# A two-layer graph kernel on one core: the last sign tile of every unit moves from VectorE to ScalarE

## Chip, cores and metric

The kernel runs on one core of a Trainium2 chip. The metric is the device time of one execution in microseconds; lower is better. Before the change it was run three times, with a median of 908.36 us (906.13 to 909.27).

## What is computed

`x` is 8192 x 64 in float32, `adj` an 8192 x 8192 matrix of 0 and 1 in int32 with about one in 512 set. Two graph layers, each behind a layer norm and with a residual:

```python
h = relu(layernorm(x))
Wh = h @ W
e = (Wh @ a1)[:, None] + (Wh @ a2)[None, :]
e = leaky_relu(e, 0.2)
att = softmax(where(adj > 0, e, -9e15), axis=1)
x = x + elu(att @ Wh)

h = relu(layernorm(x))
agg = einsum('ji,jd->id', adj, h)
out = x + relu(agg @ U.T / adj.sum(axis=0)[:, None])
```

## The kernel before, in words

A leaky ReLU has two branches, so exp(e) of an edge is a product of a factor of its row (s) and one of its column (t), with one pair of factors where s + t is positive and another where it is negative. The kernel therefore needs no exponential per edge. It needs, for every edge, on which side of zero s + t lies, and then multiplies two masks (adjacency and positive, adjacency and negative) with two tables `V` of Wh times the column factor.

The adjacency is read once from HBM. Each ring load (line 214, issued by GpSimd) brings 512 rows by 2048 columns, cast to 8 bit, into one of 12 slots of `adj_ring`. Work goes by **units** of 512 rows by 512 columns: 16 units make a **stage** (512 rows), and 16 stages make 256 units. For unit u:

- TensorE transposes the adjacency tiles into PSUM (`transposes`, line 846), one unit ahead.
- The signs of s + t are made as four int8 tiles of 128 x 512 in `G` (three buffers, `GB`). ScalarE makes three of them in `below` (line 713, function Sign with t as bias); VectorE makes the fourth in its own `below` (line 529, a comparison with the negated t in `ntcol`), two units ahead.
- VectorE makes the two masks (`masks`, lines 538 and 542): transposed adjacency AND sign, then that XOR the adjacency.
- TensorE multiplies the masks with `V` (`attend`, line 865, 32 products per unit) into four PSUM banks that add up over a stage.
- From unit 28 to 235 TensorE also adds the neighbour sums of the second layer (`sums`, line 887) for the unit 28 earlier, and VectorE adds each to SBUF (`add`, line 551). Units 16 to 27 and 236 to 255 have none; the remaining sums follow after unit 255.

At the turn of a stage ScalarE copies the attention output out of PSUM ahead of its signs for the stage's unit 2 (`scaled`, line 724, eight copies). GpSimd and VectorE normalise it; ScalarE takes part ahead of unit 5 (a Relu at line 732 and an Exp at 734) and ahead of unit 8 (a Relu at 737). The `post` functions on ScalarE, VectorE and GpSimd are those steps.

Every engine runs its instructions in the written order and waits at semaphores. So ScalarE's signs stand behind its copies and Relus, and VectorE's masks stand behind whatever comes before them. The counters: `g_ready` counts units whose ScalarE signs are done, `g_last` those of VectorE, `m2_ready` the first mask instruction of each unit, `m1_ready` the second. A sign buffer is free again when the first mask instruction of the unit three before is done.

The first units also build `V`: VectorE and GpSimd multiply Wh with the column factors (`v_part`, `v_product`, lines 589 to 591 and 252), ScalarE casts the high parts (`v_high`, lines 698 and 700), VectorE and GpSimd make the low parts (`v_low`, lines 599, 260 and 263). GpSimd then clears the accumulator of the sums with a memset (line 281), and VectorE makes a column for the mean of Wh (line 628) after unit 9's masks, which TensorE needs right behind unit 9's products.

Of the kernel before, what the change touches and what calls it, by code (L numbers as in the profile page):

```python
# [5 lines left out]
P = 128  # L6
N = 8192
D = 64
NB = N // P
B = 4  # L10
ROWS = B * P
NS = NB // B
UNIT = 512
US = N // UNIT
# [3 lines left out]
NU = NS * US  # L18
# [4 lines left out]
S_PARTS = ((512, 2048), (2048, 5120), (5120, 8192))  # L23
WORDS = UNIT // 2
PAIRS = UNIT // 256
GB = 3
# [16 lines left out]
F32 = mybir.dt.float32  # L43
# [6 lines left out]
ALU = mybir.AluOpType  # L50
# [4 lines left out]
def build(nc, x, adj, W, a, U, x1_dram, s_dram, out):  # L55
    with ExitStack() as ctx:
        signals = {}

        def sb(name, shape, dt):
            return ctx.enter_context(nc.sbuf_tensor(name, shape, dt))  # L60

        def sem(name):

            if name not in signals:
                signals[name] = ctx.enter_context(nc.semaphore(name))
            return signals[name]
# [3 lines left out]
        srow = sb("s_rows", [P, N], F32)  # L70
        V = sb("V", [P, NB, 2 * VP], F16)
        acc = sb("sums", [P, NB, HW], F32)
        G = sb("below", [P, GB, PAIRS, ROWS, 2], I8)
# [6 lines left out]
        p3 = att[:, :, 0, 0:D]  # L80
        small = sb("small", [P, 8, B], F32)
        tcol = sb("t_column", [P, NB], F32)
        ntcol = sb("neg_t_column", [P, NB], F32)
        alpha = sb("alpha", [P, NB], F32)
        beta = sb("beta", [P, NB], F32)
        ident = sb("ident", [P, P], BF16)
# [45 lines left out]
        pTw = [psT[:, i, :].bitcast(U16) for i in range(2)]  # L132
        words = ring[:].bitcast(BF16)

        g_ready, g_last, t_ready = sem("g_ready"), sem("g_last"), sem("t_ready")
        m1_ready, m2_ready = sem("m1_ready"), sem("m2_ready")
        l1_done, att_ready = sem("l1_done"), sem("att_ready")
        l2_done, added = sem("l2_done"), sem("added")
# [2 lines left out]
        def after(eng, signal, count):  # L141

            if count > 0:
                eng.wait_ge(signal, count)
# [252 lines left out]
        def _(dve):  # L397
            def need(name, count=1):
                dve.wait_ge(sem(name), count)
# [103 lines left out]
            need("i_ps_T")  # L503
            dve.tensor_scalar(neg_T2, psL[:, 1, 0:1], -SLOPE, None, ALU.mult).then_inc(sem("i_neg_T"), 1)
            dve.tensor_scalar(neg_T, psL[:, 1, 0:1], -1.0, None, ALU.mult).then_inc(sem("i_neg_T"), 1)
            dve.tensor_scalar(ntcol[:], tcol[:], -1.0, None, ALU.mult).then_inc(sem("i_neg_t"), 1)
            dve.tensor_copy(t_max, psL[:, 1, 0:1]).then_inc(sem("i_tmax"), 1)

            def row_factors():

                need("i_tmax")
                need("i_s")
                dve.tensor_scalar(z, s0, t_max, 1.0 - SLOPE, ALU.add, ALU.mult).then_inc(sem("i_z"), 1)
                need("i_z")
                dve.tensor_scalar(alpha[:], z, 0.0, None, ALU.min).then_inc(sem("i_z_alpha"), 1)
                dve.tensor_scalar(beta[:], z, -1.0, 0.0, ALU.mult, ALU.min).then_inc(sem("i_z_beta"), 1)

            def below(u):

                for k, (lo, hi) in enumerate(S_PARTS):  # L520
                    if u == lo // ROWS * US:
                        need(f"s_landed{k}", 16)
                if u == 0:
                    need("i_neg_t")
                    need("s_first")
                after(dve, m2_ready, u - GB + 1)
                rows = slice(u // US * ROWS, (u // US + 1) * ROWS)
                tile = 2 * PAIRS * (u % US) + 2 * PAIRS - 1
                dve.tensor_scalar(G[:, u % GB, PAIRS - 1, :, 1], srow[:, rows], ntcol[:, tile:tile + 1], -1.0,  # L529
                                  ALU.is_lt, ALU.mult).then_inc(g_last, 1)  # L530

            def masks(u):

                dve.wait_ge(t_ready, u + 1)
                dve.wait_ge(g_ready, u + 1)
                dve.wait_ge(g_last, u + 1)
                after(dve, l1_done, B * (u - 1))
                dve.tensor_tensor(M[:, u % 2, 1, :], pTw[u % 2],  # L538
                                  G[:, u % GB].rearrange("p q i l -> p (q i l)").bitcast(U16),
                                  ALU.bitwise_and).then_inc(m2_ready, 1)  # L540
                dve.wait_ge(m2_ready, u + 1)
                dve.tensor_tensor(M[:, u % 2, 0, :], pTw[u % 2], M[:, u % 2, 1, :],  # L542
                                  ALU.bitwise_xor).then_inc(m1_ready, 1)

            def add(v):

                ct = 2 * GT * (v % US)
                dve.wait_ge(l2_done, 2 * v + 2)
                after(dve, added, 2 * (v - US) + 2)
                held = acc[:, ct:ct + 2 * GT, :].rearrange("p (i t) w -> p i (t w)", i=2)  # L550
                dve.tensor_tensor(held, held, pair(v)[:, :, 0:GW], ALU.add).then_inc(added, 2)  # L551
# [31 lines left out]
            def v_part(c):  # L583

                tiles, buf = slice(UT * c, UT * c + UT), vt[c % 2]
                if c >= 2:
                    need("v_lo1", c - 1)
                    need("v_lo2", c - 1)
                dve.tensor_scalar(buf[:, 1, :, D], e2[:, tiles], VMAX, None, ALU.mult).then_inc(sem("v_te2"), 1)  # L589
                dve.tensor_scalar(buf[:, 0, :, D], e1[:, tiles], VMAX * LOW, None, ALU.mult).then_inc(sem("v_t1"), 1)  # L590
                dve.tensor_tensor(buf[:, 0, :, 0:D], Wh[:, tiles, 0:D], columns(ev1, tiles.start, tiles.stop, D),  # L591
                                  ALU.mult).then_inc(sem("v_t1"), 1)

            def v_low(c):

                tiles = slice(UT * c, UT * c + UT)
                need("v_hi1", c + 1)
                need("v_t1", 2 * c + 2)
                dve.scalar_tensor_tensor(out=V[:, tiles, DX:VW], in0=V[:, tiles, 0:DX], scalar=-LOW,  # L599
                                         in1=vt[c % 2][:, 0], op0=ALU.mult, op1=ALU.add).then_inc(sem("v_lo1"), 1)  # L600

            v_part(0)
            below(0)
            below(1)
            v_part(1)
            v_low(0)
            masks(0)
            for u in range(NU):
                if u == LAG + 1:
                    need("i_sums")  # L610
                if LAG < u <= HELD + LAG:
                    add(u - LAG - 1)
                if u + 2 < NU:
                    below(u + 2)
                if u + 2 < NV:
                    v_part(u + 2)
                if u + 1 < NV:
                    v_low(u + 1)
                if u == 1:
                    row_factors()  # L620
                if u + 1 < NU:
                    masks(u + 1)
                if u >= US:
                    post(u // US - 1, u % US)
                if u == 8:

                    need("i_ps_col", NB // 8)
                    dve.tensor_scalar(mean_col, ones[0:D, :], psL[0:D, 0, 0:1], 1 / N, ALU.mult,
                                      ALU.mult).then_inc(sem("i_mean_col"), 1)
                if u == 10:  # L630
                    need("i_ps_mean")
                    dve.tensor_scalar(meanW[:], psL[:, 0, 0:D], g_inv, 1.0, ALU.mult,
                                      ALU.mult).then_inc(sem("i_mean_Wh"), 1)
# [28 lines left out]
        def _(act):  # L662
# [13 lines left out]
            for g in range(8):  # L676
# [6 lines left out]
                if 1 <= g < 5:  # L683
                    q, bl = g - 1, slice(16 * (g - 1), 16 * (g - 1) + 16)
# [21 lines left out]
            def below(u):  # L706

                rows = slice(u // US * ROWS, (u // US + 1) * ROWS)
                after(act, m2_ready, u - GB + 1)
                for q in range(PAIRS):  # L710
                    for l in range(2 - q // (PAIRS - 1)):
                        tile = 2 * PAIRS * (u % US) + 2 * q + l
                        last = act.activation(G[:, u % GB, q, :, l], srow[:, rows], ACT.Sign,  # L713
                                              bias=tcol[:, tile:tile + 1])
                last.then_inc(g_ready, 1)
# [23 lines left out]
            for u in range(NU):  # L739
                for k, (lo, hi) in enumerate(S_PARTS):  # L740
                    if u == lo // ROWS * US:
                        need(f"s_landed{k}", 16)
                if u >= US and u % US == 2:
                    scaled(u // US - 1)
                if u >= US + 2:
                    post((u - 2) // US - 1, (u - 2) % US)
                below(u)
                if u < NV:
                    v_high(u)
                if u == 2:  # L750
                    need("i_z_alpha")
                    act.activation(alpha[:], alpha[:], ACT.Exp).then_inc(sem("i_alpha"), 1)
                    need("i_z_beta")
                    act.activation(beta[:], beta[:], ACT.Exp).then_inc(sem("i_beta"), 1)
# [195 lines left out]
```

## Time and profile before

| | us |
|---|---|
| median of 3 runs | 908.36 |
| lowest, highest | 906.13, 909.27 |
| the profiled execution, its own time | 909.89 |
| its span, first to last instruction | 907.9 |
| TensorE products busy | 865.9 |
| VectorE busy | 723.8 |
| ScalarE busy | 561.0 |
| GpSimd busy | 321.3 |

The profile is of one execution. Times in it count from the start of its span. In the rows PE is TensorE's products, DVE VectorE, ACT ScalarE and POOL GpSimd; L529 is line 529 of the kernel. A timeline row gives the start, the duration, the engine and line, the operation, what it writes and reads, and how many instructions the row merges; in square brackets stands how long the engine was idle before it, and what ended that.

### The profile page before, as it was taken

How to read it: one execution, taken by the hardware profiler on the slowest of the kernel's cores; microseconds unless marked ns; L12 is line 12 of the kernel's file. 1: busy time of each engine (PE TensorE's matmuls, PEld its weight loads, DVE VectorE, ACT ScalarE, POOL GpSimd, SP SyncE). 2: the span in 40 equal slices, each digit the busy share in tenths (PEclk: the TensorE clock that was granted, in tenths of full speed). 3: DMA queues.
4: the chain of work that ended last, by engine and by line, in shares of the span. 5: the costliest groups of instructions: out<-in, count | busy, mean ns of one | idle time of the engine just before them, and what ended most of it. 6: DMA issues, size and time to landing. Idle time of an engine off the chain costs nothing.

```text
span 907.9 us, 33404 instructions
## 1 busy us (share of the span) xinstructions
PE 865.9 (95%) x14676; PEld 855.1 (94%) x14676; DVE 723.8 (80%) x1258; ACT 561.0 (62%) x994; POOL 321.3 (35%) x593
## 2 busy tenths in 40 slices
PE   5687999999999999999999999999999999999997
PEld 5577999999999999999999999999999999999986
DVE  6897778888787887888787887888787887877676
ACT  4574886657666676657666676657666675777101
POOL 3563334224132424224132424224132434332323
PEclk9688999999999999999999999999999999999999
DMA  7999999796997979796997979796997979770133
GB/s 139 147 200 109 105 109 99 76 105 74 101 100 77 96 78 100 75 105 76 98 102 76 95 78 98 77 106 78 97 102 75 97 77 99 75 82 12 43 71 83
DMA packets 52017, 83.76 MB, mean 92 GB/s; under 512 B 10464, under 2 KB 18720, under 8 KB 51616
## 3 DMA queue, kind: packets, MB, share of 16 engines
q0 software_dynamic: 33792, 67.11, 75.3%
q1 hardware_dynamic: 16880, 13.47, 5.1%
q8 instruction: 115, 1.88, 0.8%
q10 hardware_dynamic: 1200, 1.05, 0.4%
q14 instruction: 30, 0.25, 0.1%
HBM read 278.73 MB, written 4.23 MB: 312 GB/s over the span
## 4 chain that ended last, share of the span: by engine, by line
PE 81%; DVE 9%; issue 3%; ACT 2%; POOL 1%; DVEq 0%; POOLq 0%; ACTq 0%
PE psA L865 45%; PE psL L887 22%; PE psT L846 10%; DVE below L529 3%; PE psA L887 2%; DVE masks L538 2%; DVE masks L542 2%; ACT below L713 2%; DVE V L599 1%; PE psA L926 1%; POOL p L299 0%; DVE sums L551 0%; PE psT L917 0%; DVE adj_ring L589 0%; DVE adj_ring L591 0%
## 5 line engine op out<-in xcount | busy, mean ns | idle before, releaser
L713 ACT ACTIVATE below<-s_rows,t_column 128x512 int8<-128x512 f32 x768 | 484.6, 719 | 81.1 <-DVE masks L538 81.1
L865 PE MATMUL psA<-V,masks 128*128 128x130 f16 x8192 | 512.3, 221 | 20.4 <-DVE masks L542 20.3
L865 PEld LDWEIGHTS psA<-V,masks 128*128 128x128 fp8e4 x8192 | 479.7, 99 | 24.1 <-issue 15.1
L551 DVE TENSOR_TENSOR sums<-sums,psL 128x516 f32<-128x516 f32 x232 | 160.5, 692 | 127.2 <-PE psL L887 117.9
L887 PE MATMUL psL<-h,adj_ring 128*128 128x129 f16 x3712 | 248.4, 220 | 1.2 <-issue 1.0
L887 PEld LDWEIGHTS psL<-h,adj_ring 128*128 128x128 fp8e4 x3712 | 219.6, 98 | 2.2 <-issue 1.6
L538 DVE TENSOR_TENSOR masks<-psT,below 128x1024 uint16<-128x1024 uint16 x256 | 174.9, 683 | 20.7 <-PE psT L846 15.1
L542 DVE TENSOR_TENSOR masks<-psT,masks 128x1024 uint16<-128x1024 uint16 x256 | 177.0, 691 | 8.9
L529 DVE TENSOR_SCALAR below<-s_rows,neg_t_column 128x512 int8<-128x512 f32 x256 | 160.8, 629 | 0.0
L846 PE MATMUL psT<-ident,adj_ring 128*128 128x128 bf16 x2048 | 157.6, 220 | 0.0
L214 POOL DMA_DIRECT2D adj_ring<-adj x64 | 52.0, 813 | 263.9 <-PE psL L887 242.5
L846 PEld LDWEIGHTS psT<-ident,adj_ring 128*128 128x128 bf16 x2048 | 126.4, 99 | 0.3
L299 POOL TENSOR_TENSOR small<-small 128x4 f32<-128x4 f32 x144 | 33.0, 229 | 86.7 <-DVE small L406 76.5
L724 ACT ACTIVATE att<-psA,alpha 128x130 f32<-128x130 f32 x64 | 24.5, 383 | 55.6 <-PE psA L865 55.6
L732 ACT ACTIVATE p<-p 128x256 f32<-128x256 f32 x16 | 6.7, 418 | 72.1 <-POOL p L299 72.1
L737 ACT ACTIVATE p<-p 128x256 f32<-128x256 f32 x16 | 6.7, 418 | 64.0 <-POOL p L299 64.0
L299 POOL TENSOR_TENSOR att<-att 128x520 f32<-128x520 f32 (+1 forms) x32 | 28.3, 884 | 34.1 <-ACT att L724 32.6
L299 POOL TENSOR_TENSOR p<-p,small 128x256 f32<-128x256 f32 x32 | 22.2, 693 | 48.8 <-DVE small L558 48.8
L299 POOL TENSOR_TENSOR p<-xb,small 128x256 f32<-128x256 f32 x16 | 10.0, 627 | 70.4 <-DVE small L563 70.4
L299 POOL TENSOR_TENSOR p<-p 128x256 f32<-128x256 f32 x32 | 24.7, 773 | 10.7 <-ACT p L732 9.5
L765 ACT ACTIVATE adj_ring<-psT 128x512 f32<-128x512 f32 x8 | 4.8, 597 | 38.1 <-PE psT L917 38.1
L887 PE MATMUL psA<-h,adj_ring 128*128 128x129 f16 x384 | 25.8, 220 | 0.1
(131 smaller groups left out, 422.6 us busy)
## 6 DMA issues: line engine op xcount, KB each, us to landing
adj_ring<-adj POOLq DMA_DIRECT2D x64, 1024.0 KB, 14.7
s_rows<-s_dram SPq DMA_DIRECT2D x2, 1536.0 KB, 18.9
xb<-x SPq DMA_DIRECT2D x16, 128.0 KB, 7.5
x_dram<-xb SPq DMA_DIRECT2D x16, 128.0 KB, 2.4
out<-adj_ring SPq DMA_DIRECT2D x8, 256.0 KB, 2.6
adj_ring<-x SPq DMA_DIRECT2D x2, 512.0 KB, 5.9
adj_ring<-x ACTq DMA_DIRECT2D x2, 512.0 KB, 6.4
s_rows<-s_dram SPq DMA_DIRECT2D x1, 768.0 KB, 9.3
```

Of the source, the lines that this page charges most:

```text
L214: pool.dma_start(ring[:, slot * N:(slot + 1) * N].rearrange("p (b j) -> p b j", b=B), adj.rearrange("(s p b) j -> s p b j", p=P, b=B)[s, : ...
L299: pool.tensor_tensor(out_, in0, in1, op).then_inc(sem(name), 1)
L529: dve.tensor_scalar(G[:, u % GB, PAIRS - 1, :, 1], srow[:, rows], ntcol[:, tile:tile + 1], -1.0, ALU.is_lt, ALU.mult).then_inc(g_last, 1)
L538: dve.tensor_tensor(M[:, u % 2, 1, :], pTw[u % 2], G[:, u % GB].rearrange("p q i l -> p (q i l)").bitcast(U16), ALU.bitwise_and).then_inc( ...
L542: dve.tensor_tensor(M[:, u % 2, 0, :], pTw[u % 2], M[:, u % 2, 1, :], ALU.bitwise_xor).then_inc(m1_ready, 1)
L551: dve.tensor_tensor(held, held, pair(v)[:, :, 0:GW], ALU.add).then_inc(added, 2)
L599: dve.scalar_tensor_tensor(out=V[:, tiles, DX:VW], in0=V[:, tiles, 0:DX], scalar=-LOW, in1=vt[c % 2][:, 0], op0=ALU.mult, op1=ALU.add).the ...
L713: last = act.activation(G[:, u % GB, q, :, l], srow[:, rows], ACT.Sign, bias=tcol[:, tile:tile + 1])
L724: act.activation(att[:, b, k, :], psA[:, b, VW * k:VW * k + VW], ACT.Copy, scale=factor[:, n:n + 1]).then_inc(att_ready, 1)
L846: last = pe.transpose(pT[u % 2][:, q * ROWS + b * P:q * ROWS + b * P + P], words[:, start:start + WORDS - PAIRS + 1:PAIRS], ident[:])
L865: last = pe.matmul(psA[:, b, VW * k:VW * k + VW], mask[:, q, b * P:b * P + P, l], V[:, tile, VP * k:VP * k + VW], start=(c == 0 and q == 0 ...
L887: last = pe.matmul(sum_bank(v, i)[:, HW * t:HW * t + HW], ring[:, start:start + P], h2[:, s % 3, b, 0:HW], start=(t == 0 and b == 0), stop ...
```

## The change

ScalarE makes all four sign tiles of each unit. VectorE's `below` goes, with the negated copy of t and the counter `g_last`; `masks` then waits for `g_ready` alone. The instruction count is 256 signs and one small copy fewer on VectorE, and 256 signs more on ScalarE.

```diff
-        ntcol = sb("neg_t_column", [P, NB], F32)
...
-        g_ready, g_last, t_ready = sem("g_ready"), sem("g_last"), sem("t_ready")
+        g_ready, t_ready = sem("g_ready"), sem("t_ready")
...
-            dve.tensor_scalar(ntcol[:], tcol[:], -1.0, None, ALU.mult).then_inc(sem("i_neg_t"), 1)
...
-            def below(u):
-
-                for k, (lo, hi) in enumerate(S_PARTS):
-                    if u == lo // ROWS * US:
-                        need(f"s_landed{k}", 16)
-                if u == 0:
-                    need("i_neg_t")
-                    need("s_first")
-                after(dve, m2_ready, u - GB + 1)
-                rows = slice(u // US * ROWS, (u // US + 1) * ROWS)
-                tile = 2 * PAIRS * (u % US) + 2 * PAIRS - 1
-                dve.tensor_scalar(G[:, u % GB, PAIRS - 1, :, 1], srow[:, rows], ntcol[:, tile:tile + 1], -1.0,
-                                  ALU.is_lt, ALU.mult).then_inc(g_last, 1)
...
-                dve.wait_ge(g_last, u + 1)
...
             v_part(0)
-            below(0)
-            below(1)
             v_part(1)
...
-                if u + 2 < NU:
-                    below(u + 2)
...
                 for q in range(PAIRS):
-                    for l in range(2 - q // (PAIRS - 1)):
+                    for l in range(2):
                         tile = 2 * PAIRS * (u % US) + 2 * q + l
                         last = act.activation(G[:, u % GB, q, :, l], srow[:, rows], ACT.Sign,
                                               bias=tcol[:, tile:tile + 1])
```

The order on VectorE around units 8 to 10, before: line 529 is the sign, 538 and 542 are the masks, 628 the mean column.

```order
L538 TENSOR_TENSOR masks<-psT,below 128x1024
L542 TENSOR_TENSOR masks<-psT,masks 128x1024
L529 TENSOR_SCALAR below<-s_rows,neg_t_column 128x512
L538 TENSOR_TENSOR masks<-psT,below 128x1024
L542 TENSOR_TENSOR masks<-psT,masks 128x1024
L628 TENSOR_SCALAR adj_ring<-adj_ring,psL 64x128
L529 TENSOR_SCALAR below<-s_rows,neg_t_column 128x512
L538 TENSOR_TENSOR masks<-psT,below 128x1024
```

The same place with the change; the lines are 17 lower there for the masks (521, 525) and 21 for the mean column (607).

```order
L521 TENSOR_TENSOR masks<-psT,below 128x1024
L525 TENSOR_TENSOR masks<-psT,masks 128x1024
L521 TENSOR_TENSOR masks<-psT,below 128x1024
L525 TENSOR_TENSOR masks<-psT,masks 128x1024
L607 TENSOR_SCALAR adj_ring<-adj_ring,psL 64x128
L521 TENSOR_TENSOR masks<-psT,below 128x1024
```

The masks of unit 9 now follow those of unit 8 directly, and the mean column is the first other instruction behind them.

The order on ScalarE at a turn of a stage, before (after the last copy of the attention output; 713 are the signs, 732 and 734 the Relu and Exp, 737 the second Relu):

```order
L724 ACTIVATE att<-psA,beta 128x130
L713 ACTIVATE below<-s_rows,t_column 128x512 x9
L732 ACTIVATE p<-p 128x256
L734 ACTIVATE att<-p 128x4x64
L713 ACTIVATE below<-s_rows,t_column 128x512 x9
L737 ACTIVATE p<-p 128x256
L713 ACTIVATE below<-s_rows,t_column 128x512 x30
```

With the change (the lines are 21 lower):

```order
L703 ACTIVATE att<-psA,beta 128x130
L692 ACTIVATE below<-s_rows,t_column 128x512 x12
L711 ACTIVATE p<-p 128x256
L713 ACTIVATE att<-p 128x4x64
L692 ACTIVATE below<-s_rows,t_column 128x512 x12
L716 ACTIVATE p<-p 128x256
L692 ACTIVATE below<-s_rows,t_column 128x512 x40
```

Three units' signs between two of these steps are now twelve instructions instead of nine, ten units' are forty instead of thirty.

## Rows read from the trace of the kernel before

**Rows 1.** The page, busy time of each engine over the span, share, instructions.

```profile
PE 865.9 (95%) x14676; PEld 855.1 (94%) x14676; DVE 723.8 (80%) x1258; ACT 561.0 (62%) x994; POOL 321.3 (35%) x593
```

**Rows 2.** The page, groups: busy us, mean ns of one, idle before and its releaser.

```profile
L713 ACT ACTIVATE below<-s_rows,t_column 128x512 int8<-128x512 f32 x768 | 484.6, 719 | 81.1 <-DVE masks L538 81.1
L865 PE MATMUL psA<-V,masks 128*128 128x130 f16 x8192 | 512.3, 221 | 20.4 <-DVE masks L542 20.3
...
L529 DVE TENSOR_SCALAR below<-s_rows,neg_t_column 128x512 int8<-128x512 f32 x256 | 160.8, 629 | 0.0
```

**Rows 3.** Timeline of VectorE, GpSimd and TensorE, units 8 to 10.

```profile
74.78 7.91 DVE L529 TENSOR_SCALAR below<-s_rows,neg_t_column 128x512 int8<-128x512 f32 x1
75.41 7.00 POOL L281 MEMSET sums<- 128x8256 f32 x1
...
76.64 1.98 PE L865 MATMUL psA<-V,masks 128*128 128x130 f16 x32
...
82.61 0.67 DVE L538 TENSOR_TENSOR masks<-psT,below 128x1024 uint16<-128x1024 uint16 x1
...
83.93 0.27 DVE L628 TENSOR_SCALAR adj_ring<-adj_ring,psL 64x128 f32<-64x128 f32 x1
...
84.16 3.62 PE L865 MATMUL psA<-V,masks 128*128 128x130 f16 x32 [5.09 <-DVE masks L542]
...
89.06 1.98 PE L865 MATMUL psA<-V,masks 128*128 128x130 f16 x32
```

**Rows 4.** The instructions of line 538: shortest, median and longest duration in ns.

```profile
L538 DVE TENSOR_TENSOR masks<-psT,below x256: 671/684/693, 37.4 to 838.4; 128x1024 uint16<-128x1024 uint16 x128
```

**Rows 5.** Timeline of TensorE, ScalarE and VectorE, units 15 to 28.

```profile
100.36 1.98 PE L865 MATMUL psA<-V,masks 128*128 128x130 f16 x32
...
103.05 5.64 ACT L713 ACTIVATE below<-s_rows,t_column 128x512 int8<-128x512 f32 x9
...
107.34 0.69 DVE L538 TENSOR_TENSOR masks<-psT,below 128x1024 uint16<-128x1024 uint16 x1 [0.38 <-PE psT L846]
...
109.72 0.42 ACT L732 ACTIVATE p<-p 128x256 f32<-128x256 f32 x1 [1.03 <-POOL p L299]
...
110.50 5.61 ACT L713 ACTIVATE below<-s_rows,t_column 128x512 int8<-128x512 f32 x9
...
114.36 0.69 DVE L538 TENSOR_TENSOR masks<-psT,below 128x1024 uint16<-128x1024 uint16 x1
...
117.89 0.42 ACT L737 ACTIVATE p<-p 128x256 f32<-128x256 f32 x1 [1.79 <-POOL p L299]
118.22 16.65 ACT L713 ACTIVATE below<-s_rows,t_column 128x512 int8<-128x512 f32 x27
...
130.77 1.98 PE L865 MATMUL psA<-V,masks 128*128 128x130 f16 x32
```

**Rows 6.** Timeline at stage turns with sums: the first, and around the last.

```profile
147.12 1.99 PE L865 MATMUL psA<-V,masks 128*128 128x130 f16 x32 [0.35 <-DVE masks L542]
...
757.71 1.98 PE L865 MATMUL psA<-V,masks 128*128 128x130 f16 x32
...
758.49 1.53 DVE L529 TENSOR_SCALAR below<-s_rows,neg_t_column 128x512 int8<-128x512 f32 x1
758.60 1.12 POOL L299 TENSOR_TENSOR att<-att 128x520 f32<-128x520 f32 x1
...
761.39 1.99 PE L865 MATMUL psA<-V,masks 128*128 128x130 f16 x32 [0.35 <-DVE masks L542]
```

**Rows 7.** Timeline of TensorE and ScalarE, units 236 to 255.

```profile
796.24 1.98 PE L865 MATMUL psA<-V,masks 128*128 128x130 f16 x32
...
803.24 1.98 PE L865 MATMUL psA<-V,masks 128*128 128x130 f16 x32
...
805.99 5.65 ACT L713 ACTIVATE below<-s_rows,t_column 128x512 int8<-128x512 f32 x9
...
838.16 3.79 PE L865 MATMUL psA<-V,masks 128*128 128x130 f16 x64
```

## The prediction

> **What bounds the kernel now.** I read the busy times first. TensorE is busy 866 of 908 us; VectorE, with all its sign work, 724; ScalarE 561 [rows 1]. The groups come next: ScalarE makes 768 sign tiles in 484.6 us, VectorE 256 in 160.8, and TensorE idles only 20.4 us ahead of the attention products, nearly all of it waiting for masks [rows 2]. So the kernel runs at TensorE's pace, and a change can win only at the few places where TensorE waits for masks. It loses wherever ScalarE, which gets the moved work, becomes slower than TensorE's pace. Both have to be looked for stage by stage, which the timeline does. I write P(u) for the start of unit u's 32 attention products, and S(u) for ScalarE's first sign of unit u.
>
> TensorE's pace has two values. Without neighbour sums a unit takes (100.36 - 89.06) / 5 = 2.26 us [rows 3, 5]: units 9 to 28, and 236 to 255 at the end. With them, units 29 to 235, sixteen units take 51.19 us (147.12 to 761.39 is twelve stages), one of them 3.68 (757.71 to 761.39) [rows 6], so the other fifteen (51.19 - 3.68) / 15 = 3.167.
>
> **What a sign costs where.** On ScalarE 27 signs in a row take 16.65 us [rows 5]; with 0.72 for the last one [rows 2] the spacing is (16.65 - 0.72) / 26 = 0.613. Three signs are 1.84 us per unit, four are 2.45. That is above 2.26 and below 3.167: in the two stretches without sums ScalarE becomes the slower engine, in the long one it does not. The total says the same: 561 + 256 x 0.613 = 718 us busy of 908.
>
> The Trainium skill (ScalarE: Activation LUTs, Rules for kernel authors) sends cheap elementwise work such as max to VectorE, not to ScalarE. It speaks against this change; the rows agree on the price of one sign, 0.629 us mean on VectorE with its waits against 0.719 on ScalarE [rows 2], but they charge it only where ScalarE sets the pace.
>
> **Part 1: the start, units 0 to 10.** At 74.78 VectorE's sign for unit 10 is held for 7.91 us, until GpSimd's memset of the sums (75.41, 7.00 us) ends; the masks of unit 9 stand behind it and start at 82.61; P(9) comes 1.55 later at 84.16, after 5.09 us of idle TensorE and at half pace (3.62 us instead of 1.98) [rows 3]. The sign goes. Next on VectorE are the masks of unit 9, then line 628 (the mean column), which is of the sign's kind: a tensor_scalar from SBUF to SBUF. I take it that the masks pass and line 628 is held until the memset ends, so that the masks of unit 10 start where those of unit 9 did and P(10) stands at 84.16 instead of 89.06: **-4.9 us**.
>
> Why the masks pass: over the whole run their first instruction took 671 to 693 ns in all 256 cases [rows 4], with GpSimd busy 35% of the time [rows 1], while the sign's mean is 629 ns [rows 2] with one of 7.91 us. No row shows masks beside a memset, so the bounds are 0 (they wait, as the sign did) and -4.9. The Trainium skill (SBUF — State Buffer, Who interferes with whom) says that a VectorE instruction with at most one SBUF input, outside the two-port modes, does not contend with GpSimd, and that a two-port one blocks for the other's whole instruction. By it the term is -4.9; by the held sign taken for all of VectorE it is 0.
>
> This needs TensorE ready by 84.16. Let d be the shift of P(8), now 76.64 [rows 3]. Up to there ScalarE's fourth sign stands ahead of the casts of V in each unit; four units of it before the casts of unit 3 make at most 4 x 0.613 = 2.5 us later. VectorE loses six signs, at most 6 x 0.629 = 3.8 us earlier. But VectorE's next instructions there (V's own products) meet the same GpSimd instructions, so most of the freed time turns into the next wait. I take d = +1.5, nearer the upper end. P(9) is then 76.64 + 2.26 + 1.5 = 80.4 and ends at 82.2. The mean product and the transposes of unit 11 follow the mean column at 82.6 by about 1.3 (87.78 to 89.06 now [rows 3]), 83.9. Any d from about 0 to 2.2 gives the same P(10); 2.5 makes it 84.5 (-4.6). With d below 0 TensorE idles over 2 us and the product may fall to half pace, 1.6 more: -3.3.
>
> **Part 2: units 15 to 28, no sums.** P(15) is 5 steps after P(10) in both kernels, since ScalarE is still ahead by its three buffers. ScalarE then copies the attention output (S(18) at 103.05, 2.69 after P(15) [rows 5]). Counted from S(18): S(19) 2.45, its last sign done 2.56 after S(19) (3 x 0.613 + 0.72), masks of 19 at 5.0. From those masks to the Relu of line 732 the chain over VectorE and GpSimd takes 2.38 (107.34 to 109.72): 7.4. Relu and Exp hold the signs 0.78 (109.72 to 110.50): S(21) 8.2, S(22) 10.6, masks of 22 at 13.2. From masks to the Relu of line 737 3.53 (114.36 to 117.89): 16.7, 0.33 for it: S(24) 17.05, S(28) 26.85. From S to P of a unit takes 2.56 + 1.55 = 4.1, so P(28) is 31.0 after S(18) and 33.6 after P(15), against 30.4 now (100.36 to 130.77) [rows 5]: **+3.2 us**.
>
> **Part 3: units 29 to 235.** Once a stage VectorE's sign is held (1.53 us at 758.49) while GpSimd works on the last stage's attention (758.60); masks and P follow late, 3.68 in place of 3.167 [rows 6]. Without the sign the masks stand there, which I take to pass. The first such P is at 147.12, the last at 761.39, 51.19 apart, so 13 of them [rows 6]: 13 x 0.513 = **-6.7 us**. ScalarE per stage: 64 x 0.613 + 2.69 for the copies with their wait + 0.78 + 0.33 = 43.0 of 50.7 us, so no pace is lost, if its waits in order fit (the third rival). Bounds: 0 (something else is held there) and -6.7.
>
> **Part 4: units 236 to 255, no sums.** The pattern of part 2, once more and longer. P(239) is 3 x 2.26 = 6.8 after P(236); S(242) is 2.75 later (803.24 to 805.99 [rows 7]); S(248) 17.05 and S(255) 34.2 after that; P(255) 4.1 more: 47.9 in all. Now: 838.16 + 1.81 (the row holds two units) - 796.24 = 43.7 [rows 7]. **+4.1 us**. Everything behind P(255) moves with it.
>
> Not on the path: the negated copy of t, one small VectorE instruction beside other work; VectorE's freed time elsewhere, since TensorE waits for nothing but masks ahead of its products [rows 2], and so for no ring load.
>
> **Sum.** -4.9 + 3.2 - 6.7 + 4.1 = -4.3. The profiled execution took 909.89, span 907.9, so 905.6 on its own clock; it lies 1.5 above the median of the runs, 908.36. As a median: **904.1 us**. With part 1 at -3.3 and a spacing of 0.631 (484.6 / 768, [rows 2]; 23 units x 4 x 0.018 = 1.7 more) it is 907.4; with shorter waits for the Relus some 902.5.
>
> **Rivals.**
> - *The mean column gets ahead of the memset.* It must start before 74.78, where the sign was already held. It would come at about 76.64 + 0.2 + 1.3 + d = 78.1 + d, so d below -3.4. For: bound -3.8. Against: GpSimd's instructions stay. Then P(10) is about 77.7, part 1 is -11.4, and the time 897.6.
> - *The masks wait for the memset too.* Part 1 is 0: P(9) stays at 84.16, the rest as above: 909.0, no change. For: the one row that shows VectorE beside the memset is a wait. Against: [rows 4].
> - *ScalarE paces the long stretch: slower.* Place: the Relu of line 737 ahead of the eighth unit of each stage. Counting from the product of the stage before, P(-1): the masks of the stage's unit 6 come after 6 steps, 19.0, plus at most 0.8 (757.71 to 758.49, [rows 6]), 19.8; the Relu 3.53 later; S of unit 8 at 23.7. TensorE needs it by 9 x 3.167 - 4.1 = 24.4. It decides from 0.7 us of extra delay on; a chain 1.5 us longer costs 0.8 x 13 = 10.4: 914.5. For: four signs per unit leave ScalarE less to catch up with. Against: the chain through VectorE should become shorter. The skill's rule above leads the same way.
> - *The place at the stage turn stays late*, held by something else: part 3 is 0, 910.8. Against: the row names the sign and nothing else.
>
> **How the numbers follow.** Forecast 0.55 (its own range 902.5 to 907.4), mean column first 0.08, masks held 0.15, ScalarE's pace 0.13, stage turn 0.09. About 0.3% (2.7 us) is what a measurement here can tell from no change. Faster by more: four fifths of the forecast and the first rival, 0.53. Slower: the third rival and most of the fourth, 0.20. Within: 0.27. The range, 900 to 911, leaves out the first rival and most of the third.
>
> **What would show it.** Right: no VectorE instruction of 7 us but the mean column; P(10) near 84; units 18 to 28 and 242 to 255 at 2.45 us with TensorE waiting for masks and masks for ScalarE; stages of 50.7 us in between. Wrong: a mask instruction beyond 0.7 us beside GpSimd; TensorE waiting for masks inside units 29 to 235; P(8) after 79.

## The result, and the profile after

The changed kernel takes **906.54 us** (median of 20 runs, 905.44 to 907.69) against 908.77 for the kernel before (20 runs beside them, 905.45 to 910.35): a ratio of 0.9978, with an interval of 0.9971 to 0.9986. It is faster by 2.2 us of the medians, half of the 4.3 forecast. The profiled execution took 906.53, span 904.4.

The page of the changed kernel, busy times and three groups (busy us, mean ns of one, idle before and its releaser):

```profile
PE 865.3 (96%) x14676; PEld 853.4 (94%) x14676; DVE 595.1 (66%) x1001; ACT 711.4 (79%) x1250; POOL 305.9 (34%) x593
...
L692 ACT ACTIVATE below<-s_rows,t_column 128x512 int8<-128x512 f32 x1024 | 635.5, 725 | 7.4 <-DVE masks L521 7.4
L844 PE MATMUL psA<-V,masks 128*128 128x130 f16 x8192 | 510.7, 221 | 12.9 <-DVE masks L525 12.6
...
L521 DVE TENSOR_TENSOR masks<-psT,below 128x1024 uint16<-128x1024 uint16 x256 | 181.1, 707 | 42.8 <-ACT below L692 23.3
```

Beside [rows 1, 2]: ScalarE went from 561 to 711 us busy (718 were forecast), VectorE from 724 to 595. ScalarE hardly waits for a free buffer any more (81.1 us before, 7.4 now); instead the masks wait 23.3 us for ScalarE. TensorE's idle time ahead of the attention products fell from 20.4 to 12.9.

The timeline of the changed kernel at the start, all engines (units 5 to 11):

```profile
59.89 1.11 DVE L582 SCALAR_TENSOR_TENSOR V<-V,adj_ring 128x520 f16<-128x520 f16 x1
...
60.92 0.68 DVE L521 TENSOR_TENSOR masks<-psT,below 128x1024 uint16<-128x1024 uint16 x1
...
73.48 1.98 PE L844 MATMUL psA<-V,masks 128*128 128x130 f16 x32
...
74.48 0.75 POOL L213 DMA_DIRECT2D adj_ring<-adj  x1 [6.57 <-issue]
75.02 7.28 DVE L607 TENSOR_SCALAR adj_ring<-adj_ring,psL 64x128 f32<-64x128 f32 x1
75.22 7.00 POOL L280 MEMSET sums<- 128x8256 f32 x1
...
75.94 6.36 DVE L521 TENSOR_TENSOR masks<-psT,below 128x1024 uint16<-128x1024 uint16 x1
...
82.35 0.43 PE L882 MATMUL psL<-identf,adj_ring 64*128 64x64 f32 x2 [4.63 <-DVE adj_ring L607]
...
83.55 3.21 PE L844 MATMUL psA<-V,masks 128*128 128x130 f16 x32
...
87.03 1.98 PE L844 MATMUL psA<-V,masks 128*128 128x130 f16 x32
```

P(8) is the row at 73.48, P(10) that at 83.55, P(11) that at 87.03; the last stood at 91.32 before (its row stands with the account of part 1). The mean column (line 607) is held 7.28 us beside the memset, as the sign was in [rows 3]. The masks of unit 10 (75.94) look held too: they end with the mean column, at 82.30. TensorE idles 4.63 us, and P(10) then runs at half pace, 3.21 us; the granted clock was 0.83 over 80 to 90, a mean of its two levels.

The timeline of ScalarE and TensorE, units 18 to 28 and 246 to 255:

```profile
98.76 7.49 ACT L692 ACTIVATE below<-s_rows,t_column 128x512 int8<-128x512 f32 x12
...
111.06 1.99 PE L844 MATMUL psA<-V,masks 128*128 128x130 f16 x32 [0.81 <-DVE masks L525]
...
115.41 0.42 ACT L716 ACTIVATE p<-p 128x256 f32<-128x256 f32 x1 [1.00 <-POOL p L298]
...
119.85 1.99 PE L844 MATMUL psA<-V,masks 128*128 128x130 f16 x32 [1.44 <-DVE masks L525]
122.30 1.99 PE L844 MATMUL psA<-V,masks 128*128 128x130 f16 x32
...
129.66 1.99 PE L844 MATMUL psA<-V,masks 128*128 128x130 f16 x32
...
814.85 19.72 ACT L692 ACTIVATE below<-s_rows,t_column 128x512 int8<-128x512 f32 x32
...
836.13 1.99 PE L844 MATMUL psA<-V,masks 128*128 128x130 f16 x32 [0.47 <-DVE masks L525]
```

Units step by 2.45 us (119.85 to 122.30) and TensorE waits for masks after each of ScalarE's two breaks. The long stretch between, busy time by stretch (PE, PEld, DVE, ACT, POOL, granted clock, DMA share, GB/s):

```profile
300.00:450.00 150.00, 150.00 (x2656) 150.00 (x2654) 97.87 (x164) 126.38 (x223) 46.12 (x99) 1.00 0.88 90
```

TensorE is busy 150.00 of 150 us, where the kernel before shows 148.95 in the same stretch. Over the whole of P(28) to P(236) it is busy 658.68 of 658.68 us, before 660.92 of 665.47: 4.55 us of idle time and 2.24 us of busy time are gone, and with them the late places at the stage turns of [rows 6]. ScalarE is busy 126.4 of 150 in the stretch shown, so it paces nothing.

| stretch | before | after | measured | forecast |
|---|---|---|---|---|
| start, P(15) | 100.36 | 96.08 | -4.28 | -4.9 |
| units 15 to 28 | 30.41 | 33.58 | +3.17 | +3.2 |
| units 28 to 236 | 665.47 | 658.68 | -6.79 | -6.7 |
| units 236 to 255 | 43.73 | 47.79 | +4.06 | +4.1 |
| behind P(255) | 67.93 | 68.27 | +0.34 | 0 |
| span | 907.9 | 904.4 | -3.5 | -4.3 |

So between the two profiled executions three of the four terms hold within 0.1 us, the start is 0.6 short, and 0.3 is lost behind P(255). But the medians moved by 2.2, not by 3.5. The kernel before does not have one time: of 37 runs of it, 10 took 904.1 to 906.4 and 27 took 907.7 to 910.8, with none between. Its profiled execution (909.89) is one of the upper ones. The experiments ask what the two groups are, and whether the parts add up.

### The profile page after: what moved, and what is told of

It reads as the page before. It is cut to its first block, busy times and chain, and to the rows that moved or that the text cites. A ratio compares the mean times of both kernels' runs of the same rounds, so it can differ in the third digit from the quotient of the medians.

```text
span 904.4 us, 33145 instructions
## 1 busy us (share of the span) xinstructions
PE 865.3 (96%) x14676; PEld 853.4 (94%) x14676; DVE 595.1 (66%) x1001; ACT 711.4 (79%) x1250; POOL 305.9 (34%) x593
## 4 chain that ended last, share of the span: by engine, by line
PE 83%; ACT 7%; DVE 4%; issue 2%; POOL 0%; POOLq 0%; DVEq 0%; ACTq 0%
PE psA L844 45%; PE psL L866 23%; PE psT L825 11%; ACT below L692 5%; PE psA L866 2%; DVE masks L521 1%; DVE adj_ring L607 1%; ACT att L703 1%; DVE V L582 1%; PE psA L905 1%; DVE masks L525 0%; DVE sums L534 0%; PE psT L896 0%; DVE adj_ring L572 0%; POOL p L298 0%
## 5 line engine op out<-in xcount | busy, mean ns | idle before, releaser
L692 ACT ACTIVATE below<-s_rows,t_column 128x512 int8<-128x512 f32 x1024 | 635.5, 725 | 7.4 <-DVE masks L521 7.4
L844 PE MATMUL psA<-V,masks 128*128 128x130 f16 x8192 | 510.7, 221 | 12.9 <-DVE masks L525 12.6
L521 DVE TENSOR_TENSOR masks<-psT,below 128x1024 uint16<-128x1024 uint16 x256 | 181.1, 707 | 42.8 <-ACT below L692 23.3
L825 PEld LDWEIGHTS psT<-ident,adj_ring 128*128 128x128 bf16 x2048 | 126.4, 99 | 0.2
L298 POOL TENSOR_TENSOR small<-small 128x4 f32<-128x4 f32 x144 | 29.0, 201 | 88.3 <-DVE small L405 78.1
L298 POOL TENSOR_TENSOR p<-p,small 128x256 f32<-128x256 f32 x32 | 19.7, 614 | 42.7 <-DVE small L541 42.7
L298 POOL TENSOR_TENSOR p<-p 128x256 f32<-128x256 f32 x32 | 21.6, 674 | 10.7 <-ACT p L711 9.5
L703 ACT ACTIVATE att<-psA,beta 128x130 f32<-128x130 f32 x64 | 24.7, 386 | 0.0
```

What stands on the lines that cost most here:

```text
L298: pool.tensor_tensor(out_, in0, in1, op).then_inc(sem(name), 1)
L521: dve.tensor_tensor(M[:, u % 2, 1, :], pTw[u % 2], G[:, u % GB].rearrange("p q i l -> p (q i l)").bitcast(U16), ALU.bitwise_and).then_inc( ...
L703: act.activation(att[:, b, k, :], psA[:, b, VW * k:VW * k + VW], ACT.Copy, scale=factor[:, n:n + 1]).then_inc(att_ready, 1)
L825: last = pe.transpose(pT[u % 2][:, q * ROWS + b * P:q * ROWS + b * P + P], words[:, start:start + WORDS - PAIRS + 1:PAIRS], ident[:])
L844: last = pe.matmul(psA[:, b, VW * k:VW * k + VW], mask[:, q, b * P:b * P + P, l], V[:, tile, VP * k:VP * k + VW], start=(c == 0 and q == 0 ...
```

## Experiments

All ran beside the kernel before; the first four share 17 runs of it, median 909.01.

**1. The kernel before, with the sign ahead of the memset.** GpSimd's memset of the sums is made to wait until VectorE's sign for unit 10 is done. Nothing else changes.

```diff
             pool.wait_ge(sem("i_sumsq"), 4)
+            pool.wait_ge(g_last, 11)
             pool.memset(acc[:], 0.0).then_inc(sem("i_sums"), 1)
```

> The kernel before, with one more wait: GpSimd's memset starts only after VectorE's sign for unit 10 is done. Theory 'start race': executions of the kernel before differ by whether that sign gets in ahead of the ring load and the memset (20 runs lie in two groups, 4 from 905.4 to 906.4 and 16 from 908.1 to 910.4; the profiled one, 909.9, shows the sign at 74.78 held by a load issued just before it). Then this kernel always takes the good side: median 905.0 to 907.0, highest run below 908, the mean column held by the memset instead of the sign, first product of unit 10 near 84. Rival 'spread elsewhere': the two groups come from another place; then the median stays at 908.5 to 909.2 and both groups are there.

Measured: 905.85 (12 runs, 904.49 to 908.53), ratio 0.9981 (0.9965 to 0.9997); the ratio is not that of the two medians, since the median of the kernel before lies in its upper group. The median is as expected. In the profile the mean column is held instead of the sign (4.27 us), and P(11) stands at 87.72 in place of 91.32; P(10), expected near 84, comes at 85.47. The bound of 908 was missed by one run (908.53), and 4 of the 12 took 907.2 to 908.5, at a mean granted clock of 0.981 to 0.982 where the other eight had 0.985 to 0.988. With one wait, and without moving a single sign to ScalarE, the kernel before is as fast as the changed one.

**2. The changed kernel, with the memset behind the mean column.**

```diff
             pool.wait_ge(sem("i_sumsq"), 4)
+            pool.wait_ge(sem("i_mean_col"), 1)
             pool.memset(acc[:], 0.0).then_inc(sem("i_sums"), 1)
```

> The changed kernel, with the memset waiting until the mean column is made (75.02 to 82.30 it was held there). Theory 'start race': nothing is held, unit 10's products start near 78.0 instead of 83.55 and at full pace, unit 11's near 80.3 instead of 87.03: 6 to 7 us less than the changed kernel, 899.5 to 900.5. Rival 'spread elsewhere', or a start that is bound by the ring loads: less than 1 us, 905.5 to 906.5.

Measured: 899.71 (6 runs, 899.23 to 901.31), ratio 0.991 (0.9888 to 0.9931), as expected. Its timeline at the start, all engines:

```profile
75.42 0.27 DVE L608 TENSOR_SCALAR adj_ring<-adj_ring,psL 64x128 f32<-64x128 f32 x1
75.82 6.99 POOL L281 MEMSET sums<- 128x8256 f32 x1 [0.17 <-DVE adj_ring L608]
...
76.35 0.69 DVE L522 TENSOR_TENSOR masks<-psT,below 128x1024 uint16<-128x1024 uint16 x1 [0.65 <-PE psT L826]
...
78.88 1.98 PE L845 MATMUL psA<-V,masks 128*128 128x130 f16 x32
79.08 0.69 DVE L522 TENSOR_TENSOR masks<-psT,below 128x1024 uint16<-128x1024 uint16 x1 [1.31 <-PE psT L826]
...
81.14 1.98 PE L845 MATMUL psA<-V,masks 128*128 128x130 f16 x32
81.34 0.69 DVE L522 TENSOR_TENSOR masks<-psT,below 128x1024 uint16<-128x1024 uint16 x1 [0.65 <-PE psT L826]
```

Three mask instructions run in 0.69 us each in the middle of the memset (75.82 to 82.81). So the 6.36 us of the mask instruction in the changed kernel were its place in the queue behind the held mean column, not a hold of its own. With the mean column free, P(10) is at 78.88 instead of 83.55, at full pace, and P(11) at 81.14 instead of 87.03.

**3. ScalarE makes all four signs, except in the stretches without sums behind unit 15.** VectorE keeps the fourth sign in units 16 to 28 and from 236 on; the masks' wait counts only VectorE's own signs. The edit is to the kernel before.

```diff
+        def by_dve(u):
+            return 16 <= u <= 28 or u >= HELD + LAG
...
-                for k, (lo, hi) in enumerate(S_PARTS):
-                    if u == lo // ROWS * US:
+                if not by_dve(u):
+                    return
...
-                dve.wait_ge(g_last, u + 1)
+                after(dve, g_last, sum(by_dve(w) for w in range(u + 1)))
...
-                    for l in range(2 - q // (PAIRS - 1)):
+                    for l in range(2 - (q == PAIRS - 1 and by_dve(u))):
```

> ScalarE makes all four signs of a unit except in units 16 to 28 and 236 to 255, where VectorE makes the fourth as before. Theory 'ScalarE paces where there are no sums': parts 2 and 4 of the prediction (+3.2 and +4.1) go away and the 6.8 us of the stages stay: 906.5 - 7.2 = 899.3, between 898.5 and 900.5. Rival 'the last stretch and units 16 to 28 are late for another reason' (VectorE's waits on ScalarE's Relu chain): at most half of it, 903 or more.

Measured: 899.17 (6 runs, 898.25 to 899.69), ratio 0.99 (0.9879 to 0.9921), as expected. TensorE's timeline, units 28, 236 and 254:

```profile
126.80 1.98 PE L868 MATMUL psA<-V,masks 128*128 128x130 f16 x32
...
785.46 1.98 PE L868 MATMUL psA<-V,masks 128*128 128x130 f16 x32
...
827.40 3.79 PE L868 MATMUL psA<-V,masks 128*128 128x130 f16 x64
```

From P(28) to P(236) it takes 658.66, as in the changed kernel (658.68): part 3 is kept. From P(236) to P(255) it takes 827.40 + 1.81 - 785.46 = 43.75, as in the kernel before (43.73): part 4 is not paid. The time is 7.4 below the changed kernel; the forecast's parts 2 and 4 together were 7.3.

**4. Both edits, of experiments 2 and 3.**

> Both edits. If the two causes are separate they add up: 906.5 - 7.2 - 6.5 = 892.8, between 891.5 and 894.5. If one hides the other (ring loads land too late for the earlier units, or VectorE's signs are held again) it stays above 896.

Measured: **892.9** (6 runs, 891.46 to 894.01), ratio 0.983 (0.9806 to 0.9853), as expected. The memset's place is worth 6.8 us on the changed kernel (906.54 to 899.71) and 6.3 here (899.17 to 892.9), so the two add up. This version beats both kernels.

**5 to 8. The kernel before, unchanged, four more profiles,** one execution each.

> The kernel before, unchanged: another profiled execution. 37 runs of it so far lie in two groups, 10 below 906.4 and 27 from 907.7 to 910.8. Theory 'start race': where this execution is of the lower group, VectorE's sign for unit 10 has run in under 1 us before GpSimd's memset starts, the masks of unit 9 pass, and unit 11's first product stands 3 to 4 us earlier than 91.32; where it is of the upper group, the sign is held 5 us or more and unit 11 stands within 1 us of 91.3. From unit 11 on all executions take the same time within 0.7 us. Rival 'spread elsewhere': unit 11 stands at the same place in both groups, and the difference arises later.

> As before_look1: start race, unit 11's first product decides the execution's time (91.3 in the upper group, 87 to 88.5 in the lower); rival, it does not.

> As before_look1: start race, unit 11's first product decides the execution's time (91.3 in the upper group, 87 to 88.5 in the lower); rival, it does not.

> As before_look1: start race, unit 11's first product decides the execution's time (91.3 in the upper group, 87 to 88.5 in the lower); rival, it does not.

The profile that the prediction was made from stands in the first line, these four below it:

| execution | sign of unit 10: start, took | load issue | P(8) | P(10) | P(11) | P(254) | span |
|---|---|---|---|---|---|---|---|
| first | 74.78, 7.91 | 74.67 | 76.64 | 89.06 | 91.32 | 838.16 | 907.9 |
| second | 77.05, 5.65 | 74.68 | 78.91 | 88.38 | 90.64 | 837.45 | 907.0 |
| third | 77.16, 5.75 | 74.88 | 79.01 | 88.51 | 90.77 | 837.59 | 906.2 |
| fourth | 75.69, 6.92 | 74.58 | 77.54 | 89.07 | 91.60 | 838.42 | 908.0 |
| fifth | 74.77, 0.48 | 75.23 | 76.62 | 84.78 | 87.04 | 833.86 | 902.4 |

The timeline of the fifth profile, all engines:

```profile
74.77 0.48 DVE L529 TENSOR_SCALAR below<-s_rows,neg_t_column 128x512 int8<-128x512 f32 x1
75.23 0.75 POOL L214 DMA_DIRECT2D adj_ring<-adj  x1 [6.16 <-issue]
75.97 7.00 POOL L281 MEMSET sums<- 128x8256 f32 x1
...
78.16 4.90 DVE L628 TENSOR_SCALAR adj_ring<-adj_ring,psL 64x128 f32<-64x128 f32 x1
...
84.78 1.97 PE L865 MATMUL psA<-V,masks 128*128 128x130 f16 x32 [0.69 <-DVE masks L542]
...
87.04 1.98 PE L865 MATMUL psA<-V,masks 128*128 128x130 f16 x32
```

and of the second, the same view:

```profile
74.68 0.75 POOL L214 DMA_DIRECT2D adj_ring<-adj  x1 [5.96 <-issue]
75.42 7.00 POOL L281 MEMSET sums<- 128x8256 f32 x1
75.72 0.69 DVE L538 TENSOR_TENSOR masks<-psT,below 128x1024 uint16<-128x1024 uint16 x1 [2.94 <-PE psT L846]
76.44 0.69 DVE L542 TENSOR_TENSOR masks<-psT,masks 128x1024 uint16<-128x1024 uint16 x1
77.05 5.65 DVE L529 TENSOR_SCALAR below<-s_rows,neg_t_column 128x512 int8<-128x512 f32 x1
...
90.64 1.98 PE L865 MATMUL psA<-V,masks 128*128 128x130 f16 x32
```

In the fifth profile the sign began 0.46 us ahead of GpSimd's load issue, took 0.48, and the unit passed; in the other four the load issue came first and the sign was held to the memset's end. The execution of the fifth took 904.48, one of the lower group; the others took 908.22 to 910.17, of the upper. (Two single runs beside these and the next profiles, 904.38 and 905.43, are of the lower group too.) The second profile shows both kinds of instruction under one memset: the two masks of unit 8 pass in 0.69 us each, and the sign behind them is held for 5.65.

From P(11) to P(254) all five take 746.81 to 746.84, so nothing in between differs. From P(11) to the end they differ by 1.2 us (815.4 to 816.6), not by the 0.7 expected. That lies behind P(254): in the first, second and fourth profile TensorE idles 0.85 to 0.97 us once, at 868 to 869, waiting for nothing that the profile shows; in the other two it does not. The theory stands: whether the sign starts ahead of the load issue, which in the first line it misses by 0.11 us and in the next three by 1.11 to 2.37, is worth 3.6 to 4.6 us of P(11).

**9 and 10. The changed kernel, two more profiles.**

> The changed kernel once more, one profile. Theory (at the start the changed kernel has one course only: its mean column comes after GpSimd's load issue and is held, the masks of unit 10 behind it): mean column held for over 4 us, P(11) between 86 and 89, time 905 to 908. From P(11) to P(254) 743 to 746 us less whatever the idle adds: with the profile of the changed kernel at 87.03 and 836.13 for P(255), 749.1 from P(11) to P(255) within 0.3. Rival (it has a fast course too, with the mean column under 1 us): P(11) at or below 83 and time near 899.

> As for the other look at the changed kernel: mean column held for over 4 us, P(11) 86 to 89, P(11) to P(255) 749.1 within 0.3, time 905 to 908; rival: mean column under 1 us, P(11) at or below 83, time near 899.

Measured: 905.87 and 905.44. The mean column starts at 76.80 and 76.75, 2.1 us behind the load issue, and is held 5.72 and 5.70; P(11) is at 87.29 and 87.21, and P(255) 749.07 and 749.05 later. The changed kernel shows one course in all three profiles.

**11 and 12. The kernel of experiment 1, two more profiles.**

> The kernel before with the memset behind the sign for unit 10, one profile more. 4 of its 12 timed executions were at 907.2 to 908.5 with a mean clock of 0.981 to 0.982, and none of those has a profile. Theory (the sign runs in under 1 us in all; the slower ones lose it earlier, as two looks at the kernel before did, whose P(8) came at 78.9 to 79.0 after half pace in units 6 and 7): P(8) near 79 where the clock is 0.981, near 76.6 to 78 where it is 0.985 or more, and P(11) follows P(8) by 9.8 to 10.2 in both. Rival (the memset still holds something in the slower ones): the sign or the masks of unit 9 held over 2 us, or P(11) more than 10.5 behind P(8).

> As for the other look with the memset behind the sign: P(8) near 79 at a clock of 0.981, 76.6 to 78 at 0.985 or more, P(11) 9.8 to 10.2 behind P(8); rival: the sign or the masks of unit 9 held over 2 us, or P(11) more than 10.5 behind P(8).

Measured: 906.59 and 905.05, clock 0.986 and 0.990. In the second, P(8) 77.79 and P(11) 87.58, 9.79 behind, at the edge of what was expected. The first missed it: P(8) came at 75.02, and P(11) at 87.93, 12.91 behind, which is more than the rival's 10.5. Its timeline, all engines:

```profile
73.17 0.48 DVE L530 TENSOR_SCALAR below<-s_rows,neg_t_column 128x512 int8<-128x512 f32 x1
...
75.27 7.00 POOL L282 MEMSET sums<- 128x8256 f32 x1
...
76.56 5.79 DVE L629 TENSOR_SCALAR adj_ring<-adj_ring,psL 64x128 f32<-64x128 f32 x1
76.76 5.87 DVE L530 TENSOR_SCALAR below<-s_rows,neg_t_column 128x512 int8<-128x512 f32 x1
...
84.08 3.56 PE L866 MATMUL psA<-V,masks 128*128 128x130 f16 x32 [0.69 <-DVE masks L543]
...
87.93 1.98 PE L866 MATMUL psA<-V,masks 128*128 128x130 f16 x32
```

The sign that the memset waits for (73.17) was free; what waits is the mean column, and the next sign beside it. So an early P(8) gains nothing: the mean column is bound to the memset's end (82.2 to 83.7), and P(11) comes at 87.0 to 87.9 in all eight profiles (of four kernels, that of experiment 3 among them) in which it, and not the sign ahead of it, is what the memset holds, with P(8) anywhere from 73.5 to 77.9. Neither profile is of an execution at 907.2 to 908.5, so what these lose stays open.

## Why the forecast of 904.1 missed

**Part 2 (+3.2), part 3 (-6.7), part 4 (+4.1): right.** They measured +3.17, -6.79 and +4.06, by the steps given: 2.45 us per unit where there are no sums, two breaks of ScalarE for the Relus, and no idle TensorE at the stage turns. Experiment 3 separates them: with parts 2 and 4 undone, the time falls by 7.4. Part 3 pays because the held sign is gone and ScalarE has time to spare (126.4 of 150 us busy). The Trainium skill (ScalarE: Activation LUTs, Rules for kernel authors), which sends cheap elementwise work such as max to VectorE, is borne out by parts 2 and 4, and not by part 3.

**Part 1 (-4.9): the step that failed,** in two ways.

*The base.* The term subtracts the held sign as if every execution of the kernel before had it. It took one profile for all of them. One of five profiles shows an execution without the hold, and 10 of 37 runs took the time of one; its P(11), 87.04, is already that of the changed kernel, 87.03. For those part 1 is 0, and parts 2 to 4 leave +0.44: the lower group's mean is 905.7, and the changed kernel is 0.8 slower than that. With the sign held, P(11) is 91.08 (mean of four profiles) against 87.18 with the change (mean of three): part 1 is -3.9 there. Over all five, P(11) is 90.27 before, and part 1 is **-3.1** on the mean, not -4.9. With parts 2 to 4 (+0.4) and what lies behind P(255) (67.4 before, with P(255) as P(254) + 1.81, and 67.6 after: +0.2) that is -2.4, against the -2.2 of the medians and the -1.9 of the means (908.44 to 906.57, 20 runs each). That they agree so well is partly luck, since one profile in five is without the hold, and 10 runs in 37. Against the upper group alone (mean 909.2) the runs moved by 2.6, where the profiles with the hold give 3.4 (-3.9, +0.4, and +0.1 behind P(255)); the 0.8 between stays open. The runs shown before the forecast hinted at it: 909.27, 908.36 and 906.13.

*The shift d of P(8) and the pace of P(10).* The forecast took d = +1.5, with P(10) at 84.16 and full pace. P(8) came 3.16 earlier (73.48 in place of 76.64; 3.1 on the means of five and three profiles). The reason given, that VectorE's freed time turns into its next wait for GpSimd, was wrong. The timeline of the kernel before, all engines:

```profile
60.41 3.01 DVE L599 SCALAR_TENSOR_TENSOR V<-V,adj_ring 128x520 f16<-128x520 f16 x1
60.70 1.06 POOL L252 TENSOR_TENSOR adj_ring<-adj_ring 128x512 f32<-128x512 f32 x1
...
63.34 0.68 DVE L538 TENSOR_TENSOR masks<-psT,below 128x1024 uint16<-128x1024 uint16 x1
...
65.31 0.65 ACT L698 ACTIVATE V<-adj_ring 128x520 f16<-128x520 f32 x1 [2.32 <-DVE adj_ring L589]
...
91.32 1.98 PE L865 MATMUL psA<-V,masks 128*128 128x130 f16 x32
```

Line 599, which makes a low part of V, took 3.01 us here beside GpSimd's work on V (3.00 to 3.01 in all five profiles); with the change the same instruction (line 582) takes 1.11 (in all three). It then starts 0.62 to 0.63 us ahead of a load issue of GpSimd, where before it started 0.55 behind. So the wait became shorter, and the masks of unit 5 start at 60.92 instead of 63.34. That GpSimd is what stretched it is read from the timeline and not tested. And ScalarE, whose fourth sign was to make units later, had room, since it idled 1.25 and 2.32 us there before, waiting for VectorE.

The forecast had named what a d below 0 does: TensorE idles and P(10) falls to half pace. That is what the trace shows: P(10) at 83.55, 5.51 earlier and 0.6 ahead of the 84.16 forecast, of which the 3.21 us in place of 1.98 gives back 1.2 (the other two profiles have 3.52 and 3.57). So the term measured -4.28 in this pair of profiles, between the value taken and the bound given for that case, -3.3.

**The masks pass, the mean column is held: right.** One of the signs announced as speaking against it did appear, a mask instruction of 6.36 us beside the memset, and it was no evidence: experiment 2 has three at 0.69 us beside the same memset, and the second profile of the kernel before has two. What the Trainium skill (SBUF — State Buffer, Who interferes with whom) says of VectorE instructions with at most one SBUF input agrees with these, which read one tile in PSUM and one in SBUF.

**The rivals.** *Mean column first* did not come: it missed the load issue by 0.54 us in the first profile (75.02 against 74.48) and by 2.1 in the other two. Its price was about right: experiment 2, which makes it come, stands at 899.71, forecast 897.6. *Masks held* fell by experiment 2, *ScalarE paces the long stretch* and *the stage turn stays late* by TensorE's 658.68 busy of 658.68 us. None of the rivals covers what happened, an old kernel that in 10 of 37 runs does not pay the cost which the change removes.

## What to carry to other kernels

Before a removed wait is booked as a gain, look at whether it occurs in every execution: runs in two groups say that it may not, and so does a held instruction that in one profile starts 0.11 us behind what holds it. A long hold can move to the next instruction of the same kind in the queue, as here from the sign to the mean column. Moving the instruction that holds (one wait on the memset, worth 6.3 and 6.8 us in two versions with the signs moved) did more here than moving the work that is held. And where work is moved to an engine with room, move it only in the stretches where that engine has the room: all four signs except in units 16 to 28 and from 236 on, with the memset later, gave 892.9, against 906.54 for all units. The kernel before with the memset behind its mean column was not run, so how much of this could be had without moving any sign at the start stays open.

## What was not expected of the hardware

The kind of the instruction decided what the memset held, within one stretch: line 607, a tensor_scalar on 64 x 128 values that takes 0.27 us when free, took 7.28 us beside a 7.00 us memset, while mask instructions on 128 x 1024 took 0.69 us beside one. And the order of two events near 75 us into the run (sign at 74.77, load issue at 75.23; or 74.78 and 74.67, and in other executions up to 2.37 us apart) made two groups of whole executions, with means 3.5 us apart.
